# A third key block per head, so that no score matmul is split by the mask

## What was changed

The k stack gets a third block of 128 columns per head: a copy of the first key block whose constant rows hold no mask, only the ones for the maxima. With it, a row-score matmul takes 256 key columns at once (blocks 0 and 1 for the first query block, blocks 1 and 2 for the second), and the second key block against all 256 queries is one column-score matmul. The eight matmuls of a head, of two heights, become five, all of full height: two with 256 columns for the row scores, one with 256 and two with 128 columns for the column scores. The DRAM buffer of parts is split into one for q and one for k, with three writes in place of one.

```diff
+KW = T + P
...
     krows[ROW_MAX:ROW_MAX + 3] = 1.0
+    plain = np.zeros((P, P), np.float32)
+    plain[ROW_MAX:ROW_MAX + 3] = 1.0
+    krows = np.concatenate([krows, plain], axis=1)
...
-    parts_d = [nc.dram_tensor(f"parts_d{p}", (3, 2, HD, H, T), BF16, kind="Internal").ap() for p in range(2)]
+    q_d = [nc.dram_tensor(f"q_parts_d{p}", (3, HD, H, T), BF16, kind="Internal").ap() for p in range(2)]
+    k_d = [nc.dram_tensor(f"k_parts_d{p}", (3, HD, H, KW), BF16, kind="Internal").ap() for p in range(2)]
...
-    kst = [sb(f"k_stack{p}", [P, H, T], BF16) for p in range(2)]
+    kst = [sb(f"k_stack{p}", [P, H, KW], BF16) for p in range(2)]
...
             for n, m, a in ((0, 3, 0), (3, 2, 1), (5, 1, 2)):
                 rows = slice(ROW_PROD + 8 * n, ROW_PROD + 8 * (n + m))
-                q = d[a, 0:1][:, :, hs, :].rearrange("n d h t -> n d (h t)")
+                q = q_d[item.p][a:a + 1, :, hs, :].rearrange("n d h t -> n d (h t)")
...
-                k = d[0:m, 1][:, :, hs, :].rearrange("n d h t -> n d (h t)")
+                k = k_d[item.p][0:m, :, hs, :].rearrange("n d h t -> n d (h t)")
...
-                sp.dma_start(parts_d[c.p].rearrange("a s d h t -> (d h) (a s) t"),
-                             parts[:, :, :].rearrange("p a (s t) -> p (a s) t", s=2)).then_inc(sem("parts_out"), 16)
+                k_rows = k_d[c.p].rearrange("a d h t -> (d h) a t")
+                sp.dma_start(q_d[c.p].rearrange("a d h t -> (d h) a t"), parts[:, :, 0:T]).then_inc(sem("parts_out"), 16)
+                sp.dma_start(k_rows[:, :, 0:T], parts[:, :, T:2 * T]).then_inc(sem("parts_out"), 16)
+                sp.dma_start(k_rows[:, :, T:KW], parts[:, :, T:T + P]).then_inc(sem("parts_out"), 16)
...
                 last = act.activation(kst[p][0:ROWS, h:h + 4, :], consts["krows"][0:ROWS, :].rearrange(
-                    "p (o t) -> p o t", o=1).to_broadcast([ROWS, 4, T]), ACT.Copy)
+                    "p (o t) -> p o t", o=1).to_broadcast([ROWS, 4, KW]), ACT.Copy)
...
-        def scores(bank, item, h, maxima, masked, transposed):
-
-
-            rows = slice(0 if masked else ROW_PROD, ROWS if maxima else ROW_MAX)
+        def row_blocks(bank, item, h):
+
+            rows = slice(0, ROW_MAX)
             for a in range(2):
-                b = a if masked else 1 - a
-                x, y = (kst, qst) if transposed else (qst, kst)
-                last = pe.matmul(bank[:, a, b * P:(b + 1) * P], x[item.p][rows, h, a * P:(a + 1) * P],
-                                 y[item.p][rows, h, b * P:(b + 1) * P], start=True, stop=True)
+                last = pe.matmul(bank[:, a, :], qst[item.p][rows, h, a * P:(a + 1) * P],
+                                 kst[item.p][rows, h, a * P:a * P + T], start=True, stop=True)
             return last
+
+        def column_blocks(bank, item, h):
+
+            rows = slice(0, ROWS)
+            q, k = qst[item.p], kst[item.p]
+            pe.matmul(bank[:, 0, 0:P], k[rows, h, 0:P], q[rows, h, 0:P], start=True, stop=True)
+            pe.matmul(bank[:, 0, P:T], k[rows, h, T:KW], q[rows, h, P:T], start=True, stop=True)
+            return pe.matmul(bank[:, 1, :], k[rows, h, P:T], q[rows, h, :], start=True, stop=True)
...
-            scores(sm_ps[h % 2], k, h, False, True, False)
-            scores(sm_ps[h % 2], k, h, False, False, False).then_inc(sem("sm_mm"), 1)
+            row_blocks(sm_ps[h % 2], k, h).then_inc(sem("sm_mm"), 1)
...
-                    scores(st_ps[j % 2], k, j, True, True, True)
+                    column_blocks(st_ps[j % 2], k, j).then_inc(sem("st_mm"), 1)
                 if w.next is not None and j <= 10:
                     row_scores(w.next, j)
-                if w.cur is not None:
-                    scores(st_ps[j % 2], w.cur, j, True, False, True).then_inc(sem("st_mm"), 1)
```

More of the change, by code:

```diff
@@ L277, in expert_rows @@
         buf = (qst[0], qst[1], kst[0], kst[1])[q]
-        return buf[0:HALF, :, :].rearrange("p h t -> p (h t)").bitcast(F32).rearrange("p (n c) -> p n c", c=P)
+        return buf[0:HALF, :, :].rearrange("p h t -> p (h t)")[:, 0:H * T].bitcast(F32).rearrange("p (n c) -> p n c", c=P)
     def sync_tail(sp):
@@ L574, in read_stack @@
             hs = slice(8 * g, 8 * g + 8)
-            d = parts_d[item.p]
             sp.wait_ge(sem("stack_const"), 2)
             if g == 0:
-                sp.wait_ge(sem("parts_out"), 16 * item.o + 16)
+                sp.wait_ge(sem("parts_out"), 48 * item.o + 48)
             if (g == 1 or isinstance(item.o, int)) and due(16 * item.o - 32 + 8 * g + 8):
@@ L917, in step @@
                     if due(16 * c.o):
-                        act.wait_ge(sem("parts_out"), 16 * c.o)
+                        act.wait_ge(sem("parts_out"), 48 * c.o)
                     for side in range(2):
```

## The computation

```python
rows = jnp.arange(Tx)
allowed = (rows[:, None] % 3 != 0) | (rows[None, :] <= rows[:, None])
att = jnp.einsum('bhqd,bhkd->bhqk', q, k) * scale      # 16 heads of 8 channels
att = jnp.where(allowed[None, None], att, neg_inf)
att = jax.nn.softmax(att, axis=-1)
y = jnp.einsum('bhqk,bhkd->bhqd', att, v)
```

## Baseline

| what | value |
|---|---|
| median of 3 runs | 1133.71 us (1132.57 to 1139.06) |
| profiled execution | 1134.35 us, span 1132.4 us |
| busy, share of span: TensorE / VectorE / ScalarE / GpSimd | 78% / 57% / 52% / 44% |
| TensorE busy from 300 to 400, 700 to 800 us | 97.75 us, 98.16 us |
| row-score matmuls, 2048 | 264.1 us, mean 229 ns |
| column-score matmuls, 2048 | 278.8 us, mean 227 ns |
| row maximum on VectorE, 512 | 345.7 us, mean 683 ns |
| Exp on ScalarE, 512 | 299.1 us, mean 598 ns |
| granted TensorE clock, 300 to 400 / 400 to 500 us | 0.88 / 0.97 of full |

### Profiler output for the unedited kernel

How to read it: one execution, slowest core, us unless ns; L and a number is a source line. 1 busy time by engine, 2 the same in 40 slices (tenths; PEclk the granted TensorE clock), 3 DMA queues, 4 the chain that set the end, 5 groups by cost and what they waited for, 6 DMA issues and landing times.

```text
span 1132.4 us, 24178 instructions
## 1 busy us (share of the span) xinstructions
PE 886.7 (78%) x8107; PEld 601.0 (53%) x8108; DVE 645.9 (57%) x1896; ACT 592.9 (52%) x1147; POOL 495.4 (44%) x837
## 2 busy tenths in 40 slices
PE   0158999788999999999999999999999955209700
PEld 0124556465666666666666666667666644208600
DVE  0355666464676667676667777666666523603344
ACT  0314466565666667666566677666666732003323
POOL 2222323231364555545455655535353567550072
PEclk9998799898898899999889999898898987558955
DMA  4231134441111111111111111111111000025223
GB/s 94 60 96 42 49 127 121 112 116 50 42 53 48 44 43 44 55 47 52 43 43 49 50 43 50 50 46 51 50 45 50 11 0 1 33 73 104 57 60 84
DMA packets 67906, 64.76 MB, mean 57 GB/s; under 512 B 11264, under 2 KB 55296, under 8 KB 67840
## 3 DMA queue, kind: packets, MB, share of 16 engines
q1 hardware_dynamic: 65792, 59.71, 18.7%
q0 software_dynamic: 2048, 4.20, 1.4%
HBM read 41.02 MB, written 22.09 MB: 56 GB/s over the span
## 4 chain that ended last, share of the span: by engine, by line
PE 56%; DMA 10%; SPq 10%; DVE 8%; POOL 6%; issue 6%; ACT 2%; another core or an unknown queue 1%; DVEq 0%; ACTq 0%; POOLq 0%
PE sm_ps L983 11%; PE st_ps L983 10%; PE pv_ps L997 9%; DMA k_stack<-parts_d 7%; PE ma_ps L1121 7%; SPq L586 4%; PE ma_ps L1109 3%; POOL xbuf_d L301 3%; PE mb_ps L1086 3%; PE sm_ps L533 2%; PE mb_ps L1109 2%; DVE maxes L788 2%; SPq L588 2%; SPq L568 2%; POOL probs L306 1%
## 5 line engine op out<-in xcount | busy, mean ns | idle before, releaser
L788 DVE TENSOR_REDUCE maxes<-sm_ps 128x2 f32<-128x512 f32 x512 | 345.7, 683 | 149.9 <-PE sm_ps L983 147.0
L886 ACT ACTIVATE probs<-st_ps 128x512 f32<-128x512 f32 x512 | 299.1, 598 | 239.9 <-PE st_ps L983 231.9
L983 PE MATMUL sm_ps<-k_stack,q_stack 113*128 113x128 bf16 (+1 forms) x2048 | 264.1, 229 | 55.3 <-DMA k_stack<-parts_d 40.2
L983 PE MATMUL st_ps<-q_stack,k_stack 116*128 116x128 bf16 (+1 forms) x2048 | 278.8, 227 | 11.4 <-DMA k_stack<-parts_d 8.7
L983 PEld LDWEIGHTS sm_ps<-k_stack,q_stack 113*128 113x128 bf16 (+1 forms) x2048 | 129.8, 97 | 143.7 <-DMA k_stack<-parts_d 37.5
L983 PEld LDWEIGHTS st_ps<-q_stack,k_stack 116*128 116x128 bf16 (+1 forms) x2048 | 158.4, 99 | 80.8 <-issue 22.8
L997 PE MATMUL pv_ps<-probs,v_pad 128*32 128x256 f32 x2048 | 149.5, 413 | 0.1
L650 POOL TENSOR_TENSOR rs_proj<-mv_proj,eps_mh 128x2 f32<-128x2 f32 x32 | 6.3, 196 | 248.2 <-DVE mv_proj L724 248.2
L1121 PE MATMUL ma_ps<-w,gel 128*128 128x128 f32 x512 | 98.0, 369 | 3.1 <-ACT gel L939 3.1
L679 POOL TENSOR_TENSOR rest<-qk,parts 128x512 f32<-128x512 f32 x32 | 37.1, 1159 | 137.8 <-ACT parts L923 137.2
L1121 PEld LDWEIGHTS ma_ps<-w,gel 128*128 128x128 f32 x512 | 90.2, 273 | 8.4 <-ACT gel L939 4.2
(11 more groups left out here) (169 smaller groups left out, 1438.3 us busy)
## 6 DMA issues: line engine op xcount, KB each, us to landing
parts_d<-parts SPq DMA_DIRECT2D x32, 384.0 KB, 2.8
q_stack<-parts_d SPq DMA_DIRECT2D x64, 96.0 KB
k_stack<-parts_d SPq DMA_DIRECT2D x64, 96.0 KB
q_stack<-parts_d SPq DMA_DIRECT2D x64, 64.0 KB
k_stack<-parts_d SPq DMA_DIRECT2D x64, 64.0 KB
xbuf_d<-zero SPq DMA_DIRECT2D x10, 256.0 KB, 3.6
ybuf_d<-v_pad SPq DMA_DIRECT2D x32, 80.0 KB, 1.6
q_stack<-parts_d SPq DMA_DIRECT2D x64, 32.0 KB
```

The source lines that it names most:

```text
L788: dve.tensor_reduce(maxes[w.next.p][:, j, :], sm_ps[j % 2][:, :, :], AX.X, ALU.max).then_inc(sem("maxed"), 1)
L886: act.activation(probs[:, j % 8, :], st_ps[j % 2][:, :, :].rearrange("p a b -> p (a b)"), ACT.Exp, scale=SCALE).then_inc(sem("exp"), 1)
L983: last = pe.matmul(bank[:, a, b * P:(b + 1) * P], x[item.p][rows, h, a * P:(a + 1) * P], y[item.p][rows, h, b * P:(b + 1) * P], start=True ...
```

## Measured

The kernel now needs 4.2% less time.

The changed kernel takes 1087.26 us (median of 10 runs, 1077.4 to 1093.98) against 1134.53 us for the kernel before on the same chips: the ratio is 0.9576, 95% interval 0.9535 to 0.9617. That is 47 us less.

What follows compares the result with a forecast made beforehand. The prediction took TensorE to bound the middle of the kernel: about 30 full steps at 1.0 us give 30 us, against about 4 us for added traffic and constant stack. It predicted 1107 us, range 1082 to 1128.

Steps and rivals of the forecast that it cites:

- TensorE sets the pace in the middle of the kernel: Mid-kernel, TensorE is busy 96 to 98 of every 100 us and most of a step's chain of waits runs through it.
- At the full clock a 128-column matmul takes 82 ns: Score matmuls: 82 ns for 128 columns at full clock, 108 at the lower; only at full clock does something beyond columns cost.
- A head loses 0.09 to 0.17 us: Score matmuls per head: 485 ns instead of 656, about 0.17 us less; with a fixed surcharge per matmul, about 0.09 less.
- Only the nine heads at the full clock gain, 0.8 to 1.5 us a step: Nine heads of a step, with TensorE in the chain, save 0.8 to 1.5 us; nothing is counted for later heads.
- VectorE takes part of the gain back: Some gain turns into waits for VectorE, which itself waits for row scores; about 30 steps are counted at 1.0 us.
- The added traffic costs about 4 us: More k bytes written and read, with slack except in first steps, and a larger constant stack: about 4 us together.
- The way to a slower kernel: TensorE waits more, gets the lower clock earlier; fp32 matmuls stretch some 2 us a step, ending near 1150 us; slower: 0.09.

## Afterwards

### Why the prediction came out inside its range, and where its reasons failed

The forecast was 1107 us, with 1082 to 1128 as its range, and the kernel took 1087.26 us, a ratio of 0.958: a gain of 47 us where 27 were forecast.

The main cause of the measured gain is the end of the changes between score matmuls of full height (113 or 116 partitions) and half height (49 or 52), not the smaller number of matmuls. Four kernels with the same data movement sort the two: with matmuls of two heights they took 1118.2 us (eight a head) and 1122.63 us (five), with full height alone 1084.1 us (eight) and 1087.26 us (five). So the heights are worth about 34 us and the number nothing. The rest is the net of the data movement: put under the old matmuls, all of it took 1118.2 us, 16 us less than before. Why a change of height costs time is not shown; half height and a start at partition 64 always came together.

Point by point:

- *TensorE sets the pace in the middle of the kernel, so faster score matmuls shorten the step.* Right: full height alone, in the kernel before, took 1092.84 us (it lets mask values into a block where they don't belong, with the same number of instructions).
- *At the full clock a 128-column matmul takes 82 ns, so something beyond the columns costs time with each, and five cost less than eight.* This is the step that failed. The 82 ns were the mean of a group of four that holds one change of height. Taken one by one, the trace of before already had starts 60 ns apart within one height and 150 ns at a change. Eight matmuls of full height take 0.45 us a head (570.11 to 570.56 us in the run with the wide matmuls cut in two), as little as five take (0.46).
- *A head loses 0.09 to 0.17 us.* It lost 0.19 (0.65 to 0.46 us), because both changes of height went.
- *Only the nine heads at the full clock gain, 0.8 to 1.5 us a step; those late in the step run at the lower clock and gain nothing.* This misread a row, and the term was too small. The four late matmuls that took 0.43 us ran at a granted clock of 1.00 (584.57 to 585.00 us); they were slow because late groups of four hold two changes of height. By the order of the kernel, 11 heads of a step have two changes and the five late ones four, 42 in all; at 85 ns each that is 3.6 us a step, an estimate. With full height alone TensorE's busy time fell from 886.7 to 780.1 us, 3.3 us for each of the 32 items. The kernel kept only 41 us of these 107, since its row scores then waited 100.1 us for the k reads where they had waited 40.2.
- *VectorE takes part of the gain back.* A smaller part than thought. TensorE's waits for the maxima grew from 9.0 to 18.6 us from 300 to 800 us, while its waits for the k stack grew from 5.1 to 41.9 us. The gain was given back to the reads of the stacks.
- *The added traffic costs about 4 us, with slack in the steady steps.* Wrong in both parts, and this was the dearest misjudgement. The third key block costs 72 to 75 us: the kernel with full height and the split buffer but without that block took 1012.2 us, against 1084.1 us with the block and the same eight matmuls. About 48 us of it are longer waits of the row scores for the k reads (94.4 us against 46.3), about 34 a longer busy time of TensorE at a lower mean clock (0.870 against 0.908). Under the old matmuls the block costs 27 to 30 us (1118.2 with it, 1088.72 with the split buffer alone; by the ratios 0.984 and 0.9603). The bytes were also counted low: half more k is written, not a third (192 KB and 96 more for an item). Against this the split of the DRAM buffer, which the prediction passed over, is worth 45 us by itself (1088.72 against about 1133.6).
- *The way to a slower kernel, a TensorE that waits more and is granted the lower clock.* It did not come as a loss. In the step shown the low stretch moved, from the late part before (0.50 to 0.51 from 585.00 to 590.60 us) to the first scores after the wait for the reads (0.50 to 0.53 for 3 us); the mean granted clock was 0.870 before and 0.874 after.

So it was luck that the number came out inside the range: the matmuls and the split gave more than was counted, the third block took more, and these errors offset each other. The 45 us of the split buffer are in the profiles about 20 us less idle time and 22 us less busy time of TensorE (mean granted clock 0.888 instead of 0.870); about half of them lie in the first steps (146 us became 128 from the first to the sixth item's feed-forward). That the k reads came faster is shown (8.95 us became 8.13 from the issue of the maxima to the landing); what in the transfer makes them faster is not.

### What to carry to other kernels

Before a pace is explained by the number of instructions, read the starts one by one: a group's mean hides a single dear transition, here 80 to 90 ns wherever matmuls over partitions 64 and up alternate with full-height ones. A slow pace is also not yet a low clock: read the granted clock of that very stretch. Matmuls filled up to full height followed each other as closely as those of half height, at equal columns (60 ns). And when the busiest engine gets faster, price what it will then wait for: a copy that spares a mask may cost more in reads on the path than it saves, and how the dimensions of a DRAM buffer are ordered can decide how fast a read of it lands.

### What the hardware showed that was not expected

- A change of height between score matmuls costs as much as one and a half 128-column matmuls (150 and 140 ns from start to start instead of 60 at a granted clock of 1.00), in both directions. At 0.50 it cost about 110 ns: four matmuls with two changes took 0.66 us (585.54 to 586.20 us before), the same columns at full height 0.43.
- Regrouping the DRAM buffer of the same bytes, so that the rows of a k read lie behind one another, lifted a read burst of mostly 33 to 98 GB/s to 115 to 180 for six slices of 0.25 us, cut SyncE's issue of the first k read from 0.69 to 0.45 us, and cut 45 us from the kernel.
- Waits of up to 1.2 us for the reads left TensorE's granted clock at 1.00 from 300 to 700 us; with waits of up to 3.2 us it was 0.91 to 0.98 in windows of 100 us, and the 16 weighting matmuls after a wait of 2.57 us took 1.86 us instead of 1.00. The length of these waits does not settle it: the kernel before had six from 300 to 800 us, none over 1.0 us, and was granted 0.88 to 0.97.
